# Second attention of a four-layer block: natural order of queries, row maxima split and turned on VectorE, products of ones in the ramp

## The diff under test

The query rows lie in natural order in both kinds of products, so the weights of a first product are 128 neighbouring columns. The four rows of maxima move to 62 to 65, side by side between the two heads (the second head's parts move from 64 to 66); the second product of the first head spans 64 rows, with zeros between. VectorE makes both parts of the maxima itself and turns them with one 32x32-block transpose; four DMAs then write four rows each in pieces of 32 elements. In periods 11 to 14 one more product, of ones with constants, goes to a bank that nobody reads at that time. The lag stays 14 periods. In the first layer a semaphore is merged with another.

```diff
+ROWS = 62
+WARM = (11, 12, 13, 14)
-        rowr = rounded("rowr", "r_tab", W3N + 2048, [C, 32])[:, :].rearrange("p (s e i q) -> p s e i q", s=2, e=2, i=2)
-        minus = r_tab[0:2, W3N + 2080:W3N + 3104]
+        rowr = rounded("rowr", "r_tab", W3N + 2048, [C, 256])[:, :].rearrange("p (s q n) -> p s q n", s=2, q=4)
+        rowt = r_tab[:, W3N + 2304:W3N + 2560].rearrange("p (s q n) -> p s q n", s=2, q=4)
+        fills = [r_tab[0:18, W3N + 2560 + 1024 * a:W3N + 3584 + 1024 * a] for a in range(2)]
...
             for m in range(PH):
                 b, pr, qh = phase(m)
-                sp.wait_ge(sem("rows_hl"), 2 * m + 2)
-                for e in range(2):
-                    for i in range(2):
-                        row = 64 * e + PARTS + i
-                        dst = stack(b)[row:row + 1, 0, pr, tile(qh)].rearrange("o (p q) -> o p q", q=4)
-                        sp.dma_start(dst.bitcast(F32), rowr[:, m % 2, e, i, :].bitcast(F32)).then_inc(sem(f"rows{m % 2}"), 16)
+                sp.wait_ge(sem("rowt"), m + 1)
+                for quarter in range(4):
+                    first = 32 * quarter
+                    dst = stack(b)[ROWS:ROWS + 4, 0, pr, tile(qh)].rearrange("r (q n) -> r q n", q=4)[:, :, first:first + 32]
+                    sp.dma_start(dst.bitcast(F32), rowt[first:first + 4, m % 2]).then_inc(sem(f"rows{m % 2}"), 16)
...
+                q0 = qh * TILE + 128 * qt
                 for e in (1, 0):
-                    rows = slice(64 * e, 64 * e + PARTS)
-                    last = mm(ps[:, bank + e, :], stack(b)[rows, 0, pr, tile(qh)].rearrange("p (n q) -> p q n", q=4)[:, qt], stack(b)[rows, 1, pr, tile(kh)])
+                    rows = slice(64 * e, 66 * e + PARTS)
+                    last = mm(ps[:, bank + e, :], stack(b)[rows, 0, pr, q0:q0 + 128], stack(b)[rows, 1, pr, tile(kh)])
...
-                rows = slice(64 * e, 64 * e + PARTS + 2)
+                rows = (slice(0, ROWS + 2), slice(64, 66 + PARTS))[e]
...
+                if q in WARM:
+                    pe.wait_ge(sem("sp2"), 8)
+                    mm(ps[:, 7, :], ones[:, :], cst[:, 0:TILE])
...
+                w2 = mm16[:, 8 * (m % 2):8 * (m % 2) + 8].rearrange("p (e q) -> p e q", e=2)
+                parts = rowr[:, m % 2, :, 0:4].rearrange("p q (e i) -> p i e q", e=2)
+                hi, lo = parts[:, 0], parts[:, 1]
                 v.tensor_tensor(mm16[:, 8 * (m % 2):8 * (m % 2) + 8], by_half[:, 0], by_half[:, 1], ALU.max).then_inc(sem("rowmax"), 1)
+                dve.wait_ge(sem("rowmax"), m + 1)
+                if m == 0:
+                    dve.wait_ge(sem("zeros"), 3)
+                if m > 1:
+                    dve.wait_ge(sem("rowt"), m - 1)
+                v.tensor_copy(hi, w2).then_inc(sem("rows_hl"), 1)
+                dve.wait_ge(sem("rows_hl"), 2 * m + 1)
+                v.tensor_tensor(lo, w2, hi.bitcast(F32), ALU.subtract).then_inc(sem("rows_hl"), 1)
+
+            def turned_rows(m):
+                dve.wait_ge(sem("rows_hl"), 2 * m + 2)
+                if m > 1:
+                    dve.wait_ge(sem(f"rows{m % 2}"), 64 * (m // 2))
+                v.transpose(rowt[:, m % 2].rearrange("p q n -> p (q n)"), rowr[:, m % 2].rearrange("p q n -> p (q n)").bitcast(F32)).then_inc(sem("rowt"), 1)
...
                     if i % 8 == 7:
                         maxima(i // 8)
+                        turned_rows(i // 8)
...
-            g.memset(minus, -1.0).then_inc(sem("zeros"), 1)
+            g.memset(rowr[:, :, :, :].bitcast(F32), 0.0).then_inc(sem("zeros"), 1)
+            g.memset(fills[0], 0.0).then_inc(sem("zeros"), 1)
+            g.memset(fills[1], -1.0).then_inc(sem("zeros"), 1)
...
-            def maxima(m):
-                w2 = mm16[:, 8 * (m % 2):8 * (m % 2) + 8].rearrange("p (e q) -> p e q", e=2)
-                hi, lo = rowr[:, m % 2, :, 0], rowr[:, m % 2, :, 1]
-                pool.wait_ge(sem("rowmax"), m + 1)
-                if m > 1:
-                    pool.wait_ge(sem(f"rows{m % 2}"), 64 * (m // 2))
-                g.tensor_copy(hi, w2).then_inc(sem("rows_hl"), 1)
-                pool.wait_ge(sem("rows_hl"), 2 * m + 1)
-                g.tensor_tensor(lo, w2, hi.bitcast(F32), ALU.subtract).then_inc(sem("rows_hl"), 1)
```

More of the change, by code:

```diff
@@ L514, in stack_rows @@
                 sp.wait_ge(sem("nlo"), b)
-                sp.wait_ge(sem("zeros"), 3)
+                sp.wait_ge(sem("zeros"), 5)
+                for a in range(2):
+                    sp.dma_start(stack(b)[PARTS:PARTS + 18, a, pr, :].bitcast(F32), fills[a]).then_inc(sem(f"stk2_{b}{pr}"), 16)
                 for e in range(2):
-                    sp.dma_start(stack(b)[64 * e + PARTS:64 * e + PARTS + 2, 1, pr, :].bitcast(F32), minus).then_inc(sem(f"stk2_{b}{pr}"), 16)
                     for a in range(2):
@@ L521, in stack_rows @@
                             src = (nlo if r == 2 - a else nhi)[first:first + HD, :].bitcast(F32)
-                            dst = stack(b)[64 * e + HD * r:64 * e + HD * (r + 1), a, pr, :]
+                            dst = stack(b)[66 * e + HD * r:66 * e + HD * (r + 1), a, pr, :]
                             sp.dma_start(dst.bitcast(F32), src).then_inc(sem(f"stk2_{b}{pr}"), 16)
@@ L702, in l0_job @@
                     if t < 2:
-                        pe.wait_ge(sem("gl"), 1)
+                        pe.wait_ge(sem("gl"), 2)
                         pe.wait_ge(sem("lnd"), t + 1)
@@ L1208, in job0 @@
                     act.wait_ge(sem("gz"), 1)
-                    nc.scalar.activation(gz, gz, ACT.Exp, scale=-1.0).then_inc(sem("ge"), 1)
+                    nc.scalar.activation(gz, gz, ACT.Exp, scale=-1.0).then_inc(sem("gl"), 1)
                 elif j in DEN:
@@ L1230, in rest0 @@
                 if j == G2:
-                    act.wait_ge(sem("ge"), 1)
+                    act.wait_ge(sem("gl"), 1)
                     nc.scalar.activation(gz, gz, ACT.Ln, bias=ones[:, 0:1]).then_inc(sem("gl"), 1)
@@ L1875, in rest1 @@
                     g.tensor_tensor(dst, dst if j else src[4], w, ALU.add).then_inc(sem("x2b" if i == 8 else "tapped"), 1)
-                    if j in (2, 5):
-                        maxima(2 + j // 5)
             pool.wait_ge(sem("yg"), 4)
@@ L1882, in _ @@
             weighted(0)
-            maxima(0)
             norm0b()
-            maxima(1)
             pool.wait_ge(sem("lnout"), 4)
             rest1()
-            maxima(4)
             pool.wait_ge(sem("x2b"), 1)
@@ L1891, in _ @@
             weighted(1)
-            for m in range(5, 8):
-                maxima(m)
             natural(3)
-            for m in range(8, 11):
-                maxima(m)
             pool.wait_ge(sem("pv2"), PERIODS // 2)
@@ L1901, in _ @@
                 g.tensor_scalar(x2[:, tile(t)], x2[:, tile(t)], gb2, 1.0, ALU.add, ALU.mult).then_inc(sem("x2g"), 1)
-            maxima(11)
             for pr in range(2):
@@ L1910, in _ @@
             g.tensor_scalar(lkbn, vv("lkbc"), float(TOK), 1.0, ALU.mult, ALU.mult).then_inc(sem("kpre"), 1)
-            for m in range(12, PH):
-                maxima(m)
             for k in range(6):
@@ L1980, in triple @@
         out = np.zeros((w.shape[0], NPAIR, 2, 64), f)
-        for r in range(3):
-            out[..., HD * r:HD * (r + 1)] = w.reshape(w.shape[0], NPAIR, 2, HD)
+        for e in range(2):
+            for r in range(3):
+                out[:, :, e, 2 * e + HD * r:2 * e + HD * (r + 1)] = w.reshape(w.shape[0], NPAIR, 2, HD)[:, :, e]
         return out.reshape(w.shape[0], -1)
@@ L2008, in pack @@
         one = np.zeros((C, 1), f)
-        one[[48, 49, 112, 113]] = -j
+        one[ROWS:ROWS + 4] = -j
         low_ = np.zeros((C, 1), f)
         for e in range(2):
-            low_[64 * e + HD * part:64 * e + HD * (part + 1)] = 1.0
+            low_[66 * e + HD * part:66 * e + HD * (part + 1)] = 1.0
         v["ls_" + w_[1]] = low_
```

## The computation

```python
q = _to_heads(_conv1x1(x, Wq, bq), N_HEADS)
k = _to_heads(_conv1x1(xp, Wk, bk), N_HEADS)
v = _to_heads(_conv1x1(xp, Wv, bv), N_HEADS)
energy = jnp.einsum('bhdq,bhdk->bhqk', q, k)
attn = jax.nn.softmax(energy, axis=-1)
out = jnp.einsum('bhdk,bhqk->bhdq', v, attn)
```

## Where the time went without the edit

| | |
|---|---|
| time, median of 2 runs | 529.9 us (526.17 to 533.64) |
| profiled execution, its own time | 523.21 us |
| span in the profile | 521.4 us |
| TensorE, VectorE, ScalarE, GpSimd busy | 95%, 71%, 67%, 20% |
| chain that ended last | TensorE 78%, ScalarE 7%, VectorE 5% |
| granted TensorE clock, 170 to 185 us | 0.69 |
| granted TensorE clock, 185 to 190 us | 0.58 |
| granted TensorE clock, 190 to 425 us | 1.00 |

### Profiler output for the unedited kernel

The page is one execution under the profiler, slowest core; times in us unless marked ns, Lnnn a source line. Parts: engine busy times, 40 slices in busy tenths (PEclk is TensorE's granted clock), DMA queues, the critical chain, the costliest instruction groups (busy, mean ns, idle before and its releaser), DMA issues.

```text
span 521.4 us, 10554 instructions
## 1 busy us (share of the span) xinstructions
PE 493.4 (95%) x4078; PEld 280.0 (54%) x4078; DVE 370.1 (71%) x691; ACT 348.9 (67%) x671; POOL 102.1 (20%) x130
## 2 busy tenths in 40 slices
PE   5899999999999999999999999999999999798996
PEld 2576676665434334444444434435574585656885
DVE  1566766557757879769799989995446556848995
ACT  2788888988444568778788878894756627347442
POOL 4010000122145669240200210051190000000000
PEclk9999999999999779999999999999999999789999
DMA  8900000000000430004302410005000000000001
GB/s 273 414 15 2 1 3 1 2 1 3 0 0 2 63 64 2 1 3 66 62 2 33 72 25 2 2 3 192 23 3 1 1 1 1 0 1 1 21 20 41
DMA packets 14785, 18.53 MB, mean 36 GB/s; under 512 B 10872, under 2 KB 11000, under 8 KB 14352
## 3 DMA queue, kind: packets, MB, share of 16 engines
q1 hardware_dynamic: 14736, 17.86, 13.0%
HBM read 11.86 MB, written 1.05 MB: 25 GB/s over the span
## 4 chain that ended last, share of the span: by engine, by line
PE 78%; ACT 7%; DVE 5%; SPq 5%; issue 3%; DMA 1%; POOL 0%; ACTq 0%; DVEq 0%; POOLq 0%
PE ps L467 70%; PE ps L638 7%; SPq L523 3%; SPq L532 1%; DVE mx L1475 1%; ACT r_p L1142 1%; ACT r_p L1144 1%; ACT r_p L1328 1%; DVE hidlo L1765 1%; ACT r_p L1178 1%; DMA xt<-in_xT 1%; ACT r_p L1170 0%; SPq L517 0%; DVE stkr L1464 0%; DVE r_p L1682 0%
## 5 line engine op out<-in xcount | busy, mean ns | idle before, releaser
L1475 DVE TENSOR_REDUCE mx<-ps 128x2 f32<-128x1024 f32 x128 | 156.2, 1225 | 30.3 <-PE ps L467 19.7
L1328 ACT ACTIVATE r_p<-ps 128x512 f32<-128x512 f32 x256 | 138.6, 595 | 38.9 <-PE ps L467 38.5
L467 PE MATMUL ps<-stkr 50*128 50x512 f32 (+1 forms) x384 | 94.9, 502 | 2.7 <-DVE mx L1475 1.3
L467 PE MATMUL ps<-r_p,r_v 128*32 128x256 f32 (+3 forms) x1344 | 96.3, 372 | 0.7 <-ACT r_o L1332 0.5
L467 PEld LDWEIGHTS ps<-stkr 50*128 50x128 f32 (+1 forms) x384 | 45.7, 254 | 54.4 <-ACT r_p L1328 34.9
L1552 DVE CUSTOM_DVE_ANT_0 r_p<-ps,r_tab 128x209 f32<-128x209 f32 (+1 forms) x128 | 45.0, 401 | 31.6 <-PE ps L467 31.6
L1170 ACT ACTIVATE r_p<-r_p,mx 128x209 f32<-128x209 f32 (+1 forms) x128 | 57.4, 486 | 7.0 <-DVE mx L1552 6.6
L467 PEld LDWEIGHTS ps<-r_p,r_v 128*32 128x32 f32 (+3 forms) x1344 | 28.3, 109 | 50.1 <-issue 38.1
L638 PEld LDWEIGHTS ps<-cst,r_p 128*95 128x95 f32 (+2 forms) x320 | 35.9, 148 | 17.7 <-issue 8.3
L638 PE MATMUL ps<-cst,r_p 128*95 128x128 f32 (+2 forms) x320 | 43.8, 276 | 1.5 <-ACT r_p L1178 1.0
L1178 ACT ACTIVATE r_p<-ps 95x512 f32<-95x512 f32 (+2 forms) x48 | 28.2, 588 | 9.0 <-PE ps L638 8.7
(11 more groups left out here) (205 smaller groups left out, 745.2 us busy)
## 6 DMA issues: line engine op xcount, KB each, us to landing
r_tab<-in_tab SPq DMA_DIRECT2D x4, 836.0 KB, 13.8
r_tab<-in_w SPq DMA_DIRECT2D x1, 2688.0 KB, 9.1
stkr<-nhi SPq DMA_DIRECT2D x32, 64.0 KB
cst<-in_cst SPq DMA_DIRECT2D x1, 1252.5 KB, 18.6
r_tab<-in_tab SPq DMA_DIRECT2D x2, 532.0 KB, 7.3
r_tab<-in_tab SPq DMA_DIRECT2D x1, 1064.0 KB, 10.3
xt<-in_xT SPq DMA_DIRECT2D x4, 256.0 KB, 7.3
stkr<-nlo SPq DMA_DIRECT2D x16, 64.0 KB
```

The source lines that it names most:

```text
L467: return nc.tensor.matmul(out, lhsT, rhs, start=start, stop=stop, **kw)
L1328: nc.scalar.activation(pa2[:, u % 12, :], ps[:, l2_bank(u), :], ACT.Exp).then_inc(sem("exp2"), 1)
L1475: v.tensor_reduce(out, ps[:, bank:bank + 2, :], AXIS.X, ALU.max).then_inc(sem("p1"), 1)
```

## Expected

In the second attention's settled stretch TensorE sets the pace at 1.35 us a period; VectorE was to become the floor, at 1.29 us at best. Sum: 529.9 - 6 - 4 + 1 = 521 us, between 511 and 531 us.

## On the chip

The edit cost 1.0% of the run time.

| | before | after |
|---|---|---|
| median of all executions | 526.62 us (40) | 529.32 us (41) |
| lowest to highest | 518.37 to 544.0 us | 524.12 to 537.97 us |
| ratio of the times, 95% interval | | 1.0104 [1.0078, 1.013] |
| profiled execution, time / span | 523.21 / 521.4 us | 527.19 / 525.4 us |
| granted clock, profiled execution | 0.976 | 0.974 |

The kernel became about 1% slower by that ratio (0.5% by the medians of all executions). Executions of one kernel spread over 14 to 26 us, the longer ones with a lower mean granted clock, and the ratio compares executions that were not disturbed.

What follows compares the result with a forecast made beforehand.

Steps and rivals of the forecast that it cites:

- the sum: Whole kernel: 529.9 us, less 6 for shorter periods, less 4 for the clock, plus 1 for the products, gives 521 us.
- Natural order shortens the weight loads: Second attention: contiguous loads take 194 ns, not 307; periods fall to 1.29 us at best, 6 to 7 us in all.
- VectorE's three new operations cost 0.8 us a phase: Second attention, per phase of eight periods: two small operations and a turn, estimated 0.8 us, 0.1 us a period.
- The rows have several periods to arrive: Row writes, second attention: finer writes in longer pieces land earlier, which hardly matters; no time counted.
- The products of ones save 4 to 5 us of clock: Second attention's slow start: if they keep the clock up, five to six periods save 0.83 us each; cost 1 to 2.
- The strongest way to the other side: Clock falls anyway, products cost full time, 16 phases stall TensorE 0.3 us at VectorE's chain, no load gain: about 538 us.

## Review

### Why the prediction was wrong

It said 521 us, a gain, and the kernel became slower by 1.0% (medians 529.32 against 526.62 us, ratio 1.0104 [1.0078, 1.013]). That 529.32 us lies inside the stated 511 to 531 us is luck: the sum began at 529.9 us, the median of two executions where forty gave 526.62, and it held no loss of this kind. **Main cause: two waits of TensorE, one new and one grown from 0.6 to 3.0 us, each followed by a stretch at half clock, ate a gain that is there.** The first is in the ramp (the start of the second attention), where VectorE's small operations on the maxima stood behind GpSimd's large ones; TensorE waited 2.2 us. The second is in phases 10 and 11 of 16, where the rows of maxima landed 3.0 us late behind the fills of the next stack (the DMAs that copy its queries and keys into place) on the same DMA queue. With GpSimd's operations held out of the way and the fills spread over more phases, all else unchanged, the kernel took 514.64 us, ratio 0.9874 [0.9801, 0.9947].

Point by point:

- *Natural order shortens the weight loads, VectorE becomes the floor, a period (an eighth of a phase) goes from 1.35 to 1.29 us: right.* The loads went from 307 to about 190 ns and a phase of eight periods without a long wait from 10.86 to 10.30 us, so a period from 1.36 to 1.29. VectorE then has little slack: eight maxima at 1.15 us and 0.85 us for joining, splitting and turning make 10.1 of the 10.30 us. With the strided weights put back alone the phase was 10.91 us and the kernel took 533.77 us, 1.0249 [1.0175, 1.0324].

- *VectorE's three new operations cost 0.8 us a phase: wrong in the ramp.* The step took the settled duration of a small operation (0.17 us) for every phase. In phase 1, set beside GpSimd's 128x1024 operations, the joining of both halves' maxima took 1.71 us and the cast (the rounded part) 1.07 us, each ending when GpSimd's operation ended; the next maximum began 3.3 us after the joining had begun, and TensorE stood 2.17 us. The same happened in phase 2 (cast 1.07 us, TensorE 0.9 us) and in phase 9 (0.59 and 0.62 us). Before the change GpSimd did the splitting itself, and its wait for VectorE's joining (4.35 us in phase 2) also kept its large operations away from it; the change removed that order with the calls, and the sum did not count it. When GpSimd was held back until the maxima of phase 1 were turned, the joining took 0.17 us, the clock did not fall there, and phase 0 ended 5.7 us earlier. The Trainium skill, "SBUF — State Buffer", section "SBUF: two separate sides", states that a VectorE operation with two SBUF inputs or in a two-port mode and a GpSimd operation exclude each other for a whole instruction; the trace agrees: joining, cast and difference were stretched, up to 2.35 us in one run or another, the 32x32-block turn never (311 to 315 ns after the change).

- *The rows have several periods to arrive, so the write path hardly matters: wrong.* The step put the path of these rows at nothing, and the trace of before had a 0.6 us wait at this very place. The queue issues the rows of phase 9, 14 fills, the rows of phase 10, 14 fills and the rows of phase 11 in a row, at about 0.6 us each. From the joining of phase 9's maxima to the landing of phase 11's rows that took 306.67 - 276.94 = 29.7 us before, with TensorE reaching the place after 29.2 us: no slack was left. After the change the same path took 310.54 - 278.34 = 32.2 us, because the first issue came 1.8 us after the joining instead of 0.7 (VectorE's parts beside GpSimd once more) and the issues themselves were longer (0.65 to 0.74 us for rows, 0.60 before; two fills in each 14 write 18 rows where they wrote two, and took 0.74 to 0.79 us against 0.60 to 0.65). TensorE again reached the place after 29.2 us and waited 3.0: its phases 8 and 9 had not become shorter, for the same two reasons on a smaller scale. With the strided weights back, TensorE needed longer for those phases and the wait was 0.7 us. With the fills issued in smaller groups it was gone.

- *The products of ones save 4 to 5 us of clock for 1 to 2 us of work: the cost right, the saving not had in this kernel.* They stretched four periods of the ramp from 1.15 to about 1.49 us (1.4 us in all), and the low stretch that began at 175.4 us before (13.7 us long) did not begin there. But the wait on VectorE brought a low stretch of 6.8 us from 185.6 us, and the wait for rows brought one of 10.2 us from 311.8 us (a third, of 3.4 us at 168.3 us, followed a 1.6 us wait for VectorE's split of a stack, before the products). At half clock a period takes 2.16 us against 1.29, so the second one alone cost 10.2 x (1 - 1.29 / 2.16) = 4.1 us. Leaving the four products out changed little: 528.7 us, ratio 1.0145 [1.0061, 1.0229]. With both waits cleared the saving shows in the profiles, phase 0 ending at 189.68 us with the products and at 194.62 without, but not for certain in the times: 514.64 against 518.89 us, with overlapping intervals of the ratios. The Trainium skill, "TensorE: Matmul & The Clock Gate", Part 1 ("The HAM clock gate"), says that the clock is gated by how busy TensorE has been; the trace agrees in kind, with a granted clock of 1.00 before the 3.0 us wait and 0.50 from 311.8 to 322.0 us, behind it.

- *The strongest way to the other side*, 538 us, named the clock and stalls at VectorE, which was the right kind, but as 0.3 us in each of 16 phases and with no gain from the loads. The runs show two or three places of 1 to 3 us, and the clock as what makes them dear.

What stays open: clearing one place alone left the times at 528.97 us (the fills spread, ratio 1.0135) and 528.67 us (GpSimd held back, ratio 1.0177), four executions each, although both profiles show a shorter second attention than after the change, by 4.6 and 6.4 us. Each of these two kernels had waits of 1.6 to 2.2 us left, with falls of the clock behind them, and the mean clock of the timed executions varied (0.955 to 0.977); so the two shares are not measured apart, only their sum. Clearing both gave a mean clock of 0.98 to 0.99 in all six executions, and of 0.961 to 0.987 when the products of ones were left out as well. How much of the 514.64 us is the change's is open too: of the 8.8 us that the profiled execution gained on the one before, 5.5 lie in the second attention, and 3.3 behind it, where a low stretch of the clock near 450 us, in a stage that both kernels share, was shorter.

### What to carry to other kernels

Before a shorter period is counted as gain, measure the slack of everything that must arrive by period: a wait of 0.6 us in the trace says that a queue is already the second bound. Work moved to VectorE is costed with what GpSimd does at that moment, not with its duration in a quiet stretch; and before a call is removed, look for what its waits kept apart. And where TensorE's clock falls after a wait, a stall of 2 or 3 us is priced with the half-clock stretch behind it, 4 us here.

### What the runs showed of the hardware

- A load of 48x128 weights with a stride of four elements took 307 ns, one of neighbouring weights 186 ns (4-byte elements).
- A 128x8 operation of VectorE took 0.17 us alone and up to 2.35 us beside 128x1024 operations of GpSimd, while the maxima read from PSUM (1.19 to 1.23 us) and the block turns (0.31 to 0.32 us) kept their durations.
- A DMA of four rows in pieces of 32 elements took its queue 0.65 to 0.74 us to issue in phase 11 (median of all 0.65); one of a single row in pieces of four elements took 0.60 us. Fewer and longer pieces were not cheaper on the queue, and landed only 0.3 us sooner there (1.71 against 2.00 us).
